# Self attention in channel-major form, with weights laid out on the host

**Trace summary.** The page is one execution under the profiler, slowest core; times in us unless marked ns, Lnnn a source line. Parts: engine busy times, 40 slices in busy tenths (PEclk is TensorE's granted clock), DMA queues, the critical chain, the costliest instruction groups (busy, mean ns, idle before and its releaser), DMA issues. The chain is left out here.

```text
span 3846.8 us, 68537 instructions
## 1 busy us (share of the span) xinstructions
PE 3317.9 (86%) x21908; PEld 2304.9 (60%) x21916; DVE 2128.7 (55%) x5418; ACT 1277.9 (33%) x4328; POOL 1423.7 (37%) x2092
## 2 busy tenths in 40 slices
PE   4999999999997999999676656658998799999945
PEld 3776776776774888888421111116776688888821
DVE  5666665665663778787520000005665566766657
ACT  1332232232232555555310000001111466666611
POOL 2555565554561344444200000001222255555537
PEclk9999999999998999999777877878999799999966
DMA  5000000000002111111579999972111211111023
GB/s 131 23 17 16 33 16 16 33 16 21 28 11 78 45 65 44 65 44 55 196 307 426 426 426 427 427 331 84 65 70 48 85 44 62 47 44 65 33 74 131
DMA packets 139587, 440.18 MB, mean 114 GB/s; under 512 B 37408, under 2 KB 40864, under 8 KB 119008
## 3 DMA queue, kind: packets, MB, share of 16 engines
q1 hardware_dynamic: 135424, 435.13, 29.4%
q10 hardware_dynamic: 4096, 4.20, 0.3%
HBM read 392.64 MB, written 46.66 MB: 114 GB/s over the span
## 5 line engine op out<-in xcount | busy, mean ns | idle before, releaser
L436 POOL TENSOR_TENSOR cross_prob<-cross_prob,cross_rsum 128x256 f32<-128x256 f32 (+1 forms) x1024 | 555.1, 568 | 715.2 <-DVE cross_rsum L822 712.4
L675 ACT ACTIVATE cross_prob<-cross_S,cross_neg_max 128x256 f32<-128x256 f32 (+1 forms) x1024 | 445.5, 453 | 137.3 <-DVE cross_neg_max L815 89.7
L436 POOL TENSOR_TENSOR self_prob<-self_prob,self_rsum 128x128 f32<-128x128 f32 (+1 forms) x512 | 249.9, 517 | 228.2 <-DVE self_rsum L822 228.2
L588 PE MATMUL cross_T<-cross_ident,cross_prob 128*128 128x128 f32 x1792 | 292.6, 280 | 15.8 <-DVE cross_probT L827 8.0
L1218 PE MATMUL experts_H<-moe_w,experts_tok 128*32 128x512 f32 x1024 | 164.2, 800 | 134.5 <-DMA moe_b<-in_L_ffn_w 128.6
L588 PEld LDWEIGHTS cross_T<-cross_ident,cross_prob 128*128 128x128 f32 x1792 | 204.8, 142 | 96.7 <-issue 57.4
L675 ACT ACTIVATE self_prob<-self_S,self_neg_max 128x128 f32<-128x128 f32 (+1 forms) x512 | 210.3, 421 | 122.4 <-DVE self_neg_max L815 72.2
L1358 POOL MEMSET norm_minus_half<- 128x2 f32 x1 | 0.1, 104 | 626.3 <-POOLq L53 626.3
L1278 DVE COPY experts_hidT<-experts_T 128x512 f32<-128x512 f32 x32 | 22.1, 691 | 372.3 <-PE experts_T L1229 372.3
L538 PE MATMUL self_A<-self_wo_f,self_zT 128*128 128x512 f32 x512 | 225.2, 593 | 1.6 <-DVE self_res L765 1.0
L675 ACT ACTIVATION_READ_ACCUMULATOR cross_prob<-cross_S,cross_neg_max 128x1 f32 x1024 | 216.6, 211 | 0.0
(11 more groups left out here) (271 smaller groups left out, 8885.3 us busy)
## 6 DMA issues: line engine op xcount, KB each, us to landing
moe_w<-in_L_ffn_w SPq DMA_DIRECT2D x64, 4096.0 KB, 34.6
cross_x_t<-x SPq DMA_DIRECT2D x32, 512.0 KB, 5.1
cross_c_t<-in_ctx SPq DMA_DIRECT2D x32, 512.0 KB, 5.9
cross_res<-x SPq DMA_DIRECT2D x32, 512.0 KB, 3.6
x<-cross_res SPq DMA_DIRECT2D x32, 512.0 KB, 2.8
self_x_t<-in_x SPq DMA_DIRECT2D x16, 512.0 KB, 4.6
self_res<-in_x SPq DMA_DIRECT2D x16, 512.0 KB, 3.6
x<-self_res SPq DMA_DIRECT2D x16, 512.0 KB, 2.8
```

The lines of the kernel that those rows point to most:

```text
L436: ins = pool.tensor_tensor(pr, pr, rsum[:, h, t:t + 1].to_broadcast([P, KQ[t]]), ALU.mult)
L588: mm = pe.transpose(TP[:, o:o + P], prob[:, h % NP, SOFF[t] + k * P:SOFF[t] + (k + 1) * P], ident[:, :])
L675: ins = act.activation(prob[:, h % NP, SOFF[t]:SOFF[t] + KQ[t]], SC[h % 4][:, SOFF[t]:SOFF[t] + KQ[t]], ACT.Exp, bias=neg_max[:, h, t:t + ...
```

**Old kernel.**

| | before |
|---|---|
| time, median of 3 runs (lowest to highest) | 3848.74 us (3847.21 to 3851.14) |
| time of the profiled execution; its span | 3848.7 us; 3846.8 us |
| busy TensorE / weight load / VectorE / ScalarE / GpSimd | 86% / 60% / 55% / 33% / 37% |
| mean granted TensorE clock | 0.923 of full speed |
| 200 us of the self attention (400 to 600 us): TensorE / VectorE / ScalarE / GpSimd | 200.0 / 122.8 / 59.0 / 114.3 us |
| 200 us of the first cross attention (1500 to 1700 us), the same engines | 198.8 / 156.1 / 114.2 / 86.5 us |
| 150 to 1080 us: matmul records of the self output projection (32 in a batch) | 416 |
| bytes read and written in HBM | 392.64 MB, 46.66 MB |

**Task.**

```python
x = x + _L0_attn_ref(_layernorm(x), ...)              # self attention, rotary, causal, d_head 64
x = x + _L0_xattn_ref(_layernorm(x), ctx, ctx, ...)   # cross attention, causal, d_head 32
x = x + _L0_ffn_ref(_layernorm(x), ...)               # 32 experts, expert choice
x = x + _L1_attn_ref(_layernorm(x), ...)              # normalised q and k, one kv vector
x = x + _L1_xattn_ref(_layernorm(x), ctx, ctx, ...)   # cross attention with biases, d_head 32
x = x + _L1_ffn_ref(_layernorm(x), ...)               # fp8 linear

# _L0_attn_ref:
q = jnp.einsum('bsd,hdk->bshk', x, W_Q) + b_Q
k = jnp.einsum('bsd,hdk->bshk', x, W_K) + b_K
v = jnp.einsum('bsd,hdk->bshk', x, W_V) + b_V
q = _apply_rotary(q, sin, cos)   # x * cos + concat(-x[32:], x[:32]) * sin over the 64 channels of a head
k = _apply_rotary(k, sin, cos)
scores = jnp.einsum('bqhd,bkhd->bhqk', q, k) / ATTN_SCALE
scores = jnp.where(causal[None, None], scores, -jnp.inf)
pattern = jax.nn.softmax(scores, axis=-1)
z = jnp.einsum('bhqk,bkhd->bqhd', pattern, v)
out = jnp.einsum('bqhd,hdm->bqm', z, W_O) + b_O
```

**Change tried.** In the self attention q and k are projected straight into channel-major form: weights stationary, the 256 tokens moving. The host permutes their columns so that one group of 128 partitions holds the first halves of four heads, and a second group the second halves. So the two channels of a rotation lie on the same partition, ScalarE copies each half out with its bias (`before_rotation`), VectorE makes the two products (`rotation`), GpSimd adds them (`rotated`), and the scores of a head are the sum of two matmuls over 32 rows. The steps P and the transposes of q and k are gone. The context of the heads and the output weights of the self attention are split into high and low parts like the other operands (zTs, wos), by ScalarE and VectorE. All stages get their weights in the layout they use from the host (`layouts`), and the cross attentions get the context transposed, so the steps C leave TensorE: ScalarE and VectorE split it out of SBUF. Weights are loaded in 1 MB pieces. The accumulator banks have a semaphore each (`freed`), and all lists of steps are new.

```diff
     "self": {
         "PE": (
-                "Q1 T12- PV5- Q2 T13- Q3 S1 PV6- T14- P110 T15- P111 T0 PV7- S2 S3 V11 T1 V10 T2 O0- Q4 T3 PV0 Q5 T4 O1- S4 X0+ "
-                "X1+ T5 S5 PV1 Q6 T6 P000+ P001+ P100+ Q7 S6 PV2 T7 P101+ T8 P010+ P011+ T9 Q0+ PV3 S7 T10 V01+ S0+ PV4 T11 "
-                "V00+"),
+                "PV4- S0 PV5- T12- Q1 T13- K1 T14- Q2 T15- K2 T0 PV6- S1 PV7- Q3 T1 K3 T2 O0- O1- T3 PV0 S2 PV1 T4 V11 T5 V10 "
+                "T6 PV2 X0+ X1+ T7 S3 PV3 T8 Q0+ K0+ T9 V00+ T10 V01+ T11"),
...
-    NP = 4 if rotary else 8
+    NP = 8 if rotary else 8
     NPT = 4 if rotary else 8
...
+            def rotated(key, n):
+
+                which, g = "QK".index(key[0]), key[1]
+                to = (QT, KT)[which][:, g % n_qt, :]
+                pool.wait_ge(rot_mul, n * 2 * NG + 2 * g + which + 1)
+                pool.tensor_tensor(to, to, turned.rearrange("p a s -> p (a s)"), ALU.add).then_inc(rot_ok, 1)
...
+            def weights_for(n):
+
+                if isinstance(n, int) and n == 0:
+                    pe.wait_ge(w_lo, len(PIECES))
...
+            def channels(out, w, src, cols):
+                return split_products(pe, out, [((w[0][:, k, cols:cols + P], w[1][:, k, cols:cols + P]), (src[0][:, k, :], src[1][:, k, :]))
+                                                for k in range(KD)])
+
+            def q_or_k(key, n, part):
+
+                which, g = "QK".index(key[0]), key[1]
+                out = bank_for(key, n, [("X", 0), ("X", 1)] * (key == X_USER)) if part != 1 else A[BANK[key]]
+                weights_for(n)
+                for a in range(2):
+                    if part is None or part == a:
+                        mm = channels(out[:, a * S:(a + 1) * S], (wqs, wks)[which], xT, (2 * g + a) * P)
+                if part != 0:
+                    full(mm, key, n)
...
-            def rotated_transposes(key, n):
                 g = key[1]
-                pe.wait_ge(rot, 2 * (n * P_PER + P_PER // CH * (g // (NT // CH) + 1)))
-                out = bank_for(key, n)
-                for j, src in enumerate((q_t, k_t)):
-                    for t in range(T):
-                        mm = pe.transpose(out[:, (j * T + t) * P:(j * T + t + 1) * P], src[:, t, g * P:(g + 1) * P], ident[:, :])
-                full(mm, key, n)
...
-                if rotary:
-                    for k in range(NT):
-                        if part is None or part == k // (NT // 2):
-                            mm = pe.matmul(out[:, :], zT[:, k, t * P:(t + 1) * P], wo_f[:, k, :], start=(k == 0), stop=(k == NT - 1))
-                else:
-                    mm = split_products(pe, out[:, :], [
-                        ((zTs[0][:, k, t * P:(t + 1) * P], zTs[1][:, k, t * P:(t + 1) * P]),
-                         (wos[0][:, k, :], wos[1][:, k, :])) for k in range(KD)], part)
+                mm = split_products(pe, A[BANK[key]][:, :], [
+                    ((zTs[0][:, k, t * P:(t + 1) * P], zTs[1][:, k, t * P:(t + 1) * P]),
+                     (wos[0][:, k, :], wos[1][:, k, :])) for k in range(NV)], part)
...
+                halves = QW // S
+                for t in range(T):
+                    for a in range(halves):
+                        for i in range(G):
+                            r = i * 32
+                            mm = pe.matmul(SC[i][:, SOFF[t]:SOFF[t] + KQ[t]], QT[r:r + 32, g % n_qt, a * S + t * P:a * S + (t + 1) * P],
+                                           KT[r:r + 32, g % n_qt, a * S:a * S + KQ[t]], start=(a == 0), stop=(a == halves - 1),
+                                           tile_position=(r, 0))
...
+            def context_hi(key, n):
+                j = key[1]
+                act.wait_ge(c_ok, n * 16 + 16)
+                if not (isinstance(n, int) and n == 0):
+                    act.wait_ge(a_full, uses.at(C_LAST, n - 1) + 1)
+                act.activation(cT[0][:, 2 * j:2 * j + 2, :], c_t[:, 2 * j:2 * j + 2, :], ACT.Copy).then_inc(c_hi, 1)
+
+            def before_rotation(key, n, off):
+
+                which, g, bank = "QK".index(key[0]), key[1], BANK[key]
+                act.wait_ge(a_full, uses.at(key, n) + 1)
+                after(act, rot_mul, n, 2 * NG, 2 * g + which - 1, off)
+                for a in range(2):
+                    col = (bq_c, bk_c)[which][:, 2 * g + a:2 * g + a + 1]
+                    ins = act.activation(raw[:, which, a, :], A[bank][:, a * S:(a + 1) * S], ACT.Identity, bias=col, scale=(SCALE, 1.0)[which])
+                ins.then_inc(a_free[bank], freed[bank].adds(key, n))
...
+            def rotation(key, n, off):
+                which, g, bank = "QK".index(key[0]), key[1], BANK[key]
+                dve.wait_ge(a_free[bank], freed[bank].at(key, n) + 1)
+                after(dve, rot_ok, n, 2 * NG, 2 * g + which, off)
+                after(dve, s_full, n, H, G * (g + 1 - n_qt), off)
+                dve.tensor_tensor(turned[:, :, :], raw[:, which, ::-1, :], sinT[:, :, :], ALU.mult)
+                dve.tensor_tensor((QT, KT)[which][:, g % n_qt, :].rearrange("p (a s) -> p a s", a=2), raw[:, which, :, :],
+                                  cosT[:, :].rearrange("p (o s) -> p o s", o=1).to_broadcast([P, 2, S]), ALU.mult).then_inc(rot_mul, 1)
...
+def layouts(inputs):
...
+    for name in ("L0_ffn_gate_w", "L1_attn_Wq", "L1_attn_Wk", "L1_attn_Wv", "L1_ffn_weight",
+                 "L0_xattn_Wq", "L0_xattn_Wk", "L0_xattn_Wv", "L0_xattn_Wo",
+                 "L1_xattn_Wq", "L1_xattn_Wk", "L1_xattn_Wv", "L1_xattn_Wo"):
+        made[name] = np.asarray(inputs[name]).T
+    made["ctx_1024"] = np.asarray(inputs["ctx_1024"]).transpose(0, 2, 1)
+    for w, b in (("L0_attn_W_Q", "L0_attn_b_Q"), ("L0_attn_W_K", "L0_attn_b_K")):
+        made[w] = np.asarray(inputs[w]).reshape(4, 4, D, 2, 32).transpose(2, 0, 3, 1, 4).reshape(D, -1)
+        made[b] = np.asarray(inputs[b]).reshape(4, 4, 2, 32).transpose(0, 2, 1, 3).reshape(-1, P).T
+    made["L0_attn_W_V"] = np.asarray(inputs["L0_attn_W_V"]).transpose(1, 0, 2).reshape(D, -1)
+    made["L0_attn_W_O"] = np.asarray(inputs["L0_attn_W_O"]).reshape(-1, D)
...
```

More of the change, by code:

```diff
@@ L124, with __init__ @@
 class Uses:
-    def __init__(self, order, kinds, before, n_batch):
-        self.keys = [(key, off) for key, off, part in order if key[0] in tuple(kinds) and part != 0]
+    def __init__(self, order, keys, n_batch):
+        self.keys = [(key, off) for key, off, part in order if key in keys and part != 0]
         self.n, self.n_batch = len(self.keys), n_batch
+        self.places = {key: i for i, (key, _) in enumerate(self.keys)}
         offs = [off for _, off in self.keys]
[L133 to L137, removed]
+        assert offs[0] <= 0 or min(offs) == 1
+        self.lead = offs.index(1)
     def count(self, key):
-        i = self.place(key)
-        return (1 - self.keys[i][1]) * self.n + self.before + i
+        i = self.places[key]
+        return (1 - self.keys[i][1]) * self.n - self.lead + i
     def at(self, key, n):
         return n * self.n + self.count(key)
-    def bank(self, key):
-        assert self.n % 2 == 0
-        return (self.before + self.place(key)) % 2
     def adds(self, key, n):
@@ L248, in attention_phase, with user @@
     TOFF = [sum(S - QK[j] for j in range(k)) for k in range(T)]
-    NP = 4 if rotary else 8
+    NP = 8 if rotary else 8
     NPT = 4 if rotary else 8
[L251 to L256, removed]
-    TAKES = {e: [h for h in range(H) if TAKEN[h] == e] for e in ("ACT", "DVE")}
[L259 to L264, removed]
+    n_qt = 2 if rotary else 4
+    QW = 2 * S if rotary else S
+    A_KEYS = [key for key, _, part in PE_ORDER if key[0] in ("X", "Q", "K", "V", "O") and part != 0]
+    assert len(A_KEYS) % 2 == 0
+    BANK = {key: i % 2 for i, key in enumerate(A_KEYS)}
+    uses = Uses(PE_ORDER, A_KEYS, n_batch)
+    freed = [Uses(PE_ORDER, [k for k in A_KEYS if BANK[k] == i], n_batch) for i in range(2)]
+    hi = Uses(PE_ORDER, [k for k in A_KEYS if k[0] == "X" or (k[0] == "Q" and not rotary)], n_batch)
+    TAKEN = {key[1]: e for e, order_ in (("ACT", ACT_ORDER), ("DVE", DVE_ORDER)) for key, _, _ in order_ if key[0] == "take"}
+    TAKES = {e: [h for h in range(H) if TAKEN[h] == e] for e in ("ACT", "DVE")}
+    PIECES = [(w, c) for c in range(CH) for w in "QKV"] + [("O", c) for c in range(CH)]
+    def user(kinds, last=False):
+        steps = [(-off, i, key) for i, (key, off, part) in enumerate(PE_ORDER) if key[0] in kinds]
+        return max(steps)[2] if last else min(steps)[2]
+    X_USER = user(("Q", "K", "V") if rotary else ("Q",))
+    C_USER, C_LAST = (None, None) if rotary else (user(("Q", "V")), user(("Q", "V"), True))
     with Phase(nc, name) as ph:
@@ L300, in attention_phase @@
[L300 to L303, removed]
+            raw = ph.sb("raw", [P, 2, 2, S])
+            turned = ph.sb("turned", [P, 2, S])
+            cosT = ph.sb("cosT", [P, S])
+            sinT = ph.sb("sinT", [P, 2, S])
         else:
```

(128 more changed lines are left out.)

483 lines of the change are left out of this document (175 added, 308 removed), and 23 rows, old and new, of the table ORDERS.

**Estimate beforehand.** TensorE, never idle in self attention and 99% busy in the cross stages' steady part, was taken as the bound: 3849 - 80 (self attention batches) - 28 (context transposes) - 76 (setups) = 3665 us, range 3610 to 3720 us.

**Effect.** The edit saved 4.5% of the run time.

| | before | after |
|---|---|---|
| time, median | 3849.06 us | 3670.88 us |
| lowest to highest | 3847.21 to 3851.14 us | 3670.20 to 3673.43 us |
| ratio after / before, 95% interval | | 0.9546 [0.9533, 0.956] |
| span of the profiled execution | 3846.8 us | 3668.7 us |
| mean granted TensorE clock | 0.923 | 0.926 |

What follows compares the result with a forecast made beforehand.

Steps and rivals of the forecast that it cites:

- Transposes of q and k: Self attention, TensorE: removing eight steps of four transposes per batch, 0.44 us each, takes 3.5 us off a batch.
- Output projection: Self attention: 24 split matmuls take 5.5 us per token tile, not 6.86; 2.7 us less over two tiles.
- Scores and narrower projections: Self attention: 256-column projections of q and k and twice as many score matmuls, half the rows each, add 1.2 us a batch.
- Context transposes: Both cross stages: two steps of four transposes per batch go, at 0.44 us each, 28 us less over 32 batches.
- Setups: Stage starts: faster weight loads (22 us) and no weight transposes (18 us per cross stage, 14, 4) save 76 us together.
- The feared chain: Self attention: keys pass three engines, about 3.4 us; 1.9 us open at 128 rotations would add 240 us; slower 0.03.

**Why the prediction was right in direction and sum, and where its terms missed.**

The forecast was 3665 us with a range of 3610 to 3720 us; 3670.88 us were measured. The main cause is shown. In the self attention, TensorE's issue time is the time of the stage, and the change takes 6.2 us of it from each of 16 batches (71.29 to 65.07 us): 3.94 us of transposes of q and k and 2.84 us of output projection, less 0.55 us by which the other matmuls together cost more. The self attention gives 112.5 of the 178 us, 14.6 of them ahead of its first projection. Work put back on TensorE alone brought the time back one for one: 32 transposes per batch that nothing waits for cost 48 us, and the output projection in plain float32 cost another 48 us, while both kernels kept the new rotation, the new lists and the splitting on ScalarE and VectorE. What the layouts from the host gave at the starts of the stages, 56 us, is read from the two traces; no run took them back alone.

**Transposes of q and k: right in kind, a little low.** The forecast priced the eight steps of four transposes at 0.44 us each, 3.5 us a batch, from one such step in the trace; the mean over ten batches is 3.94. Put back directly ahead of a projection a step cost only 0.36 us, so about 1.1 us of the 3.94 belongs to where the steps stood.

**Output projection: right.** Forecast 2.7 us a batch, measured 2.84 in the trace and 2.77 by the reverse. The Trainium skill, page "FP8 and Floating Point Precision", section "TensorE Precision Notes", says that a true float32 product takes four passes through the array. If a split matmul is one pass, three in place of four would be a ratio of 0.75, an estimate from that page; the trace has 10.99 / 13.83 = 0.79. The direction agrees, the measured ratio decides.

**Scores and narrower projections: sized far too high, and for the scores with the wrong sign.** The forecast allowed 1.2 us a batch for matmuls of 256 columns and for twice as many score matmuls. The projections of q and k did cost 0.67 us more. The scores got 0.56 us cheaper: a record over 64 rows cost 104 ns on average, one over 32 rows, with four heads side by side, 48 ns. Together they cost 0.1 us. This is most of why the self attention gained 98 us after its first projection where 80 were forecast. The Trainium skill, page "TensorEngine Tiling (Array Packing)", section "Overview", puts the speedup of tiling at up to 2x for a small dimension of at most 64 and up to 4x for at most 32. From the one to the other that would be a factor of 2, an estimate from that page. The cost per record here fell by a factor of 2.2, a little more than that: two matmuls over 32 rows are no dearer than one over 64.

**Context transposes: right in the second cross attention, more than half lost in the first.** The forecast took 0.88 us off a batch in both. The second went from 40.75 to 39.90 us. The first went only from 37.89 to 37.57 us. The step that failed is that a removed step is worth its own spacing there. One of the two context steps stood between two transposes of probabilities that share a single PSUM bank. The second of the two waits for the copy out of that bank, so the pair is 1.16 us apart with or without the step. A run with the old order of steps, context steps left out, has such a pair with nothing between them, 1.16 us apart with 0.67 us idle; its batch took 37.45 us, 0.44 less than before the change, the price of one of the two steps. The new order costs the other 0.12 us. In the second cross attention the new list has no such pair. Yet eight transposes per batch added elsewhere cost 0.84 us a batch in the first and 0.89 us in the second cross attention: TensorE's work sets both, and only work inside a wait is free. Putting a step of scores into the wait didn't help: that run was 14 us slower than the changed kernel. VectorE, which works in a fixed order, had to mask these later scores before it emptied the bank of the heads' context, and TensorE waited 1.21 us for that bank.

**Setups: 56 of 76 us.** The self attention's first projection was forecast at 31 us and started at 38.5. The forecast had 8 MB loaded at 372 GB/s, some 22 us of its 31. The trace shows another mechanism: the weights come in eight pieces of 1 MB through three staging buffers, and from the fourth piece on a load is issued only when VectorE has split the piece that lay in its buffer. The sixth piece, the last of q, k and v, was there at 26.6 us, and the low parts of x were ready at 32.9. The first projection waits 5.6 us more, for the split output weights, which it doesn't use. That 32.9 is near the 31 of the forecast is luck. With the wait for the output weights moved to the output projection the first projection started at 33.2 us, but the stage ended only 2.0 to 4.3 us earlier. The first cross attention gained 11.3 us of 18, the second 17.0 of 18, the normalised attention 14.2 of 14. In the fp8 stage the forecast took 4 us off for the weight transposes and the stage got 1.4 us longer. TensorE was waiting for VectorE's chain over the weights there, 29.06 us in the kernel before, and the transposes overlapped VectorE's next work. The last line of that chain before and after:

```profile
3717.35 2.29 DVE L1677 TENSOR_TENSOR fp_wb<-fp_large,fp_small 128x2048 bf16<-128x2048 f32 x1
```

```profile
3539.00 2.29 DVE L1607 TENSOR_TENSOR fp_wT<-fp_large,fp_small 128x2048 bf16<-128x2048 f32 x1
```

It starts 26.6 us after the end of the last matmul of the stage before in the one and 27.8 us after it in the other: nothing was removed from the chain that sets this start.

**The feared chain.** The forecast's strongest way to a slower kernel was the rotation, which now passes ScalarE, VectorE and GpSimd in a row: it might have kept TensorE waiting 1.9 us at each of 128 rotations. It didn't. TensorE's visible idle time in a steady batch of the self attention is 0.5 us in all. In 800 us of that stage 1.9 us of it was for GpSimd's normalised probabilities and 4.4 us had no cause that the profile names; none is put down to the rotation.

That the sum was only 6 us off is luck. The terms missed both ways: 18 us too little in the self attention's batches, 20 too much in the setups, 5 too much in the first cross attention's batches.

**What to carry to other kernels.**

Where TensorE issues without a pause, price a change by the distance from start to next start in the timeline, over a whole batch and not one step, and count every kind of matmul, the narrower ones too. Before taking off a step's cost, look at what stands on both sides of it: a step between two users of the same buffer may be filling a wait, and then its removal gives nothing. Before moving a step in one engine's list, look at what stands behind its consumer in the other engines' lists, as that work moves with it. A stage's first matmul should wait for the operands it reads; a wait for the whole load shows in the profile as a releaser that the instruction doesn't read.

**What the runs showed that was not expected.**

- Scores over 32 rows in four row groups issue at 48 ns a record, those over 64 rows in two groups at 104 ns; splitting a head's 64 channels over two accumulating matmuls was free.
- Four transposes of 128x128 float32 cost 0.35 us ahead of a projection, and about 0.49 us in the places where those of q and k stood.
- A step of scores moved into a wait of 0.66 us lengthened the batch by 0.87 us, since VectorE handles these scores ahead of emptying a bank, and TensorE then waited 1.21 and 0.26 us elsewhere.
- Loads through three staging buffers started only as the splits freed the buffers: six pieces of 1 MB were there after 26.6 us.
